# Value sums over all keys in three fp32r passes, a ring of four inputs, and small operations moved between engines

**Profiler page.** The page is one execution under the profiler, slowest core; times in us unless marked ns, Lnnn a source line. Parts: engine busy times, 40 slices in busy tenths (PEclk is TensorE's granted clock), DMA queues, the critical chain, the costliest instruction groups (busy, mean ns, idle before and its releaser), DMA issues.

```text
span 604.1 us, 12425 instructions
## 1 busy us (share of the span) xinstructions
PE 502.7 (83%) x3016; PEld 389.1 (64%) x3016; DVE 457.8 (76%) x2249; ACT 360.4 (60%) x868; POOL 337.1 (56%) x370
## 2 busy tenths in 40 slices
PE   9699999999999999999985569979888178877730
PEld 6577786777867877778763248868666166756530
DVE  4778888888888888888989448957766188888880
ACT  3567887676666675676652116757665077777730
POOL 1020236565465654665666762777777437767775
PEclk9999999999999999999998669989999678897755
DMA  6800000110001000110001564554332145455310
GB/s 173 263 9 2 1 8 30 37 33 23 24 32 38 28 22 24 37 38 22 28 32 34 131 153 116 150 151 131 100 100 61 34 115 150 137 141 149 102 42 0
DMA packets 54676, 43.83 MB, mean 73 GB/s; under 512 B 10825, under 2 KB 48409, under 8 KB 54608
## 3 DMA queue, kind: packets, MB, share of 16 engines
q1 hardware_dynamic: 44240, 25.44, 16.1%
q0 software_dynamic: 9216, 17.07, 8.7%
q10 hardware_dynamic: 1152, 0.54, 0.4%
HBM read 22.73 MB, written 22.35 MB: 75 GB/s over the span
## 4 chain that ended last, share of the span: by engine, by line
PE 51%; DVE 12%; issue 11%; SPq 9%; POOL 7%; DMA 4%; ACT 3%; ACTq 1%; POOLq 0%; DVEq 0%
PE value_sum L572 9%; PE turned L552 8%; POOL partial_rows L459 5%; PE scores L472 4%; PE scores L474 4%; PE scores L473 4%; SPq L349 4%; SPq L356 3%; DMA partial_rows<-row_out,row_in 3%; PE work L581 3%; PE scores L711 2%; POOL out_dram L459 2%; DVE raw_max L991 2%; PE value_sum L472 2%; PE value_sum L474 2%
## 5 line engine op out<-in xcount | busy, mean ns | idle before, releaser
L423 POOL DMA_INDIRECT routed_rows<-x,place x128 | 124.2, 970 | 62.2 <-issue 34.5
L459 POOL DMA_INDIRECT out_dram<-row_out,row_in x80 | 78.6, 983 | 44.7 <-issue 24.0
L459 POOL DMA_INDIRECT partial_rows<-row_out,row_in x80 | 78.6, 983 | 37.9 <-issue 21.0
L775 ACT ACTIVATE probs<-scores,minus_max 128x1024 f32<-128x1024 f32 x64 | 71.6, 1119 | 29.9 <-DVE minus_max L993 29.6
L991 DVE TENSOR_REDUCE raw_max<-scores 128x1 f32<-128x1024 f32 x64 | 78.1, 1220 | 11.9 <-PE scores L474 11.6
L786 ACT COPY pT<-turned 128x512 f32<-128x512 f32 x64 | 37.4, 584 | 69.5 <-PE turned L552 69.0
L893 ACT ACTIVATE actT<-turned,g_cols 128x128 f32<-128x128 f32 x160 | 60.2, 456 | 29.9 <-PE turned L725 28.2
L552 PE MATMUL turned<-ident,probs 128*128 128x128 f32 x512 | 66.6, 273 | 3.7 <-ACT probs L775 3.7
L552 PEld LDWEIGHTS turned<-ident,probs 128*128 128x128 f32 x512 | 59.1, 141 | 13.6 <-ACT probs L775 6.5
L397 POOL TENSOR_TENSOR rstd<-var,minus_half 128x4 f32<-128x4 f32 x16 | 16.6, 1040 | 84.9 <-DVE var L1023 84.9
L883 ACT ACTIVATE normed<-scores,row_rstd 128x128 f32<-128x128 f32 x160 | 45.4, 371 | 30.7 <-DVE row_rstd L1292 30.7
(11 more groups left out here) (231 smaller groups left out, 1170.8 us busy)
## 6 DMA issues: line engine op xcount, KB each, us to landing
row_in<-routed_rows SPq DMA_DIRECT2D x160, 66.0 KB
partial_in<-partial_rows SPq DMA_DIRECT2D x80, 64.0 KB
x_tok<-in_L_attn_x_dram SPq DMA_DIRECT2D x8, 512.0 KB, 4.4
routed_rows<-x,place POOLq DMA_INDIRECT x128, 2.3
routed_rows<-pad_row SPq DMA_DIRECT2D x24, 66.0 KB, 3.3
partial_rows<-row_out,row_in POOLq DMA_INDIRECT x80
out_dram<-row_out,row_in POOLq DMA_INDIRECT x80
partial_rows<-pad_row SPq DMA_DIRECT2D x16, 64.0 KB
```

Source lines behind the costliest of these rows:

```text
L423: pool.indirect_dma_start(routed[s], bass.IndirectOffsetOnAxis(ap=place[rows_buffer(C)][:, t, s:s + 1], axis=0), x1[rows_buffer(C)][:, t, ...
L459: pool.indirect_dma_start(target, bass.IndirectOffsetOnAxis(ap=index, axis=0), row_out[g % OUT_BUFFERS][:, t, :], None, bounds_check=size ...
L775: act.activation(probs[s % 2][:], scores[s % 2][:].rearrange("p a b -> p (a b)"), ACT.Exp, bias=minus_max[:, s % 2:s % 2 + 1], accum_out=t ...
```

**Timings so far.**

- median of 3 runs: 606.63 us (605.0 to 854.67)
- profiled execution, its own time: 605.89 us
- its span: 604.1 us
- mean granted TensorE clock: 0.915
- TensorE busy: 502.7 us (83%)
- VectorE busy: 457.8 us (76%)
- ScalarE busy: 360.4 us (60%)
- GpSimd busy: 337.1 us (56%)

**Reference program.**

```python
scores = jnp.einsum('bqd,bkd->bqk', q, k) * scaling
attn = jax.nn.softmax(scores, axis=-1)
out = jnp.einsum('bqk,bkd->bqd', attn, v)
x = _layernorm(x + (out @ w_out.T + b_out))
logits = x @ Wr + br
topk_w, topk_idx = jax.lax.top_k(softmax(logits), 2)      # weights then divided by their sum
h = gelu(_layernorm(x @ W1[e] + b1[e]) * g1[e] + be1[e])
y = sum over the two experts of topk_w * (h @ W2[e] + b2[e])
return _layernorm(x + y)
```

**Modification.** The value sums take three fp32r passes for all eight key tiles, so the high and low parts of inputs and transposed probabilities are kept for all of them. The four-buffer ring of inputs makes room for that. The two operations that turn the maximum into the exponential's bias go from VectorE to ScalarE (there was one on VectorE), the logits, the token numbers and the conversion of places go to GpSimd, and the gates are computed with fewer operations on VectorE. TensorE does five fewer warm-up products, and skips some waits in the first batch element.

```diff
-            x_tok = [sb1(f"x_tok{i}", [P, TILES, D]) for i in range(NB)]
+            x_tok = [sb1(f"x_tok{i}", [P, TILES, D]) for i in range(INPUTS)] * (NB // INPUTS)
-            x_hi = [sb1(f"x_hi{i}", [P, KH, D], F32R) for i in range(2)]
-            x_lo = [sb1(f"x_lo{i}", [P, KH, D], F32R) for i in range(2)]
-            pT = [[sb1(f"pT{i}_{h}", [P, KH, CW], F32R if h else F32) for h in range(2)] for i in range(2)]
-            pT_lo = [sb1(f"pT_lo{i}", [P, KH, CW], F32R) for i in range(2)]
+            x_hi = [sb1(f"x_hi{i}", [P, KT, D], F32R) for i in range(2)]
+            x_lo = [sb1(f"x_lo{i}", [P, KT, D], F32R) for i in range(2)]
+            pT = [sb1(f"pT{i}", [P, KT, CW], F32R) for i in range(2)]
+            pT_lo = [sb1(f"pT_lo{i}", [P, KT, CW], F32R) for i in range(2)]
...
 # SyncE
-            for n in range(2, NB):
+            for n in range(2, INPUTS):
                 sp.wait_ge(x_in[n - 2], 16)
                 sp.dma_start(x_tok[n][:], x_v[n]).then_inc(x_in[n], 16)
...
+            for n in range(INPUTS, NB):
+                sp.wait_ge(proj_filled, PROJECTIONS * (n - INPUTS) + 2)
+                sp.wait_ge(x_lo_ready, n - INPUTS + 1)
+                sp.wait_ge(res_ready, 4 * (n - INPUTS) + 4)
+                sp.dma_start(x_tok[n][:], x_v[n]).then_inc(x_in[n], 16)
...
 # GpSimd
             def scale(C):
...
+                wait(pool, mask_ready, C)
+                pool.tensor_tensor(logits[:, :, 0:E], summed[:, :, D:DE],
+                                   rstd[:, c, :].rearrange("p (t a) -> p t a", a=1).to_broadcast([P, CHUNK, E]),
+                                   ALU.mult).then_inc(logits_ready, 1)
+                pool.wait_ge(logits_ready, 2 * C + 1)
+                pool.tensor_tensor(logits[:, :, 0:E], logits[:, :, 0:E],
+                                   br_bc[:].rearrange("p (a e) -> p a e", a=1).to_broadcast([P, CHUNK, E]),
+                                   ALU.add).then_inc(logits_ready, 1)
...
             def low_inputs(n):
                 pool.wait_ge(x_hi_ready, n + 1)
-                pool.tensor_tensor(x_lo[n % 2][:], x_tok[n][:, KH:KT, :], x_hi[n % 2][:].bitcast(F32),
+                pool.tensor_tensor(x_lo[n % 2][:], x_tok[n][:], x_hi[n % 2][:].bitcast(F32),
                                    ALU.subtract).then_inc(x_lo_ready, 1)
+            def addresses(C):
+                b, n, c = rows_buffer(C), C // 2, C % 2
+                pool.wait_ge(x1_ready, C + 1)
+                pool.iota(x1[b][:, :, TOKEN:TOKEN + 1].bitcast(I32), [[1, CHUNK], [0, 1]], base=n * S + CHUNK * c,
+                          channel_multiplier=TILES).then_inc(addresses_ready, 1)
+                pool.wait_ge(place_ready, C + 1)
+                if b == c:
+                    for s in range(2):
+                        wait(pool, scattered[s][c], 16 * CHUNK * (C // 2))
+                pool.tensor_copy(place[b][:], place_f[:]).then_inc(addresses_ready, 1)
+                pool.tensor_copy(x1[b][:, :, PLACE:PLACE + 1].bitcast(U32), place_f[:, :, 1:2])\
+                    .then_inc(addresses_ready, 1)
...
 # TensorE
             def turn(s):
                 pe.wait_ge(probs_ready, s + 1)
+                wait(pe, pT_ready, s)
                 for h in range(2):
-                    wait(pe, pT_ready[h], s)
...
             def weigh(C, r):
...
                 for k in (2 * r, 2 * r + 1):
-                    h, i = k // KH, k % KH
-                    ends = dict(start=(k == 0), stop=(k == KT - 1))
-                    if h:
-                        mm = three_passes(value_sum[:], x_hi[n % 2][:, i, :], x_lo[n % 2][:, i, :],
-                                          pT[c][h][:, i, :], pT_lo[c][:, i, :], **ends)
-                    else:
-                        mm = pe.matmul(value_sum[:], x_tok[n][:, k, :], pT[c][h][:, i, :], **ends)
+                    mm = three_passes(value_sum[:], x_hi[n % 2][:, k, :], x_lo[n % 2][:, k, :],
+                                      pT[c][:, k, :], pT_lo[c][:, k, :], start=(k == 0), stop=(k == KT - 1))
...
             def route_step(n, j, C, projecting):
                 r = j % CHUNK
-                if r == 3:
+                if r == 3 or C < 2:
                     return
...
             pe.wait_ge(warm_ready, 1)
-            for _ in range(10):
+            for _ in range(8):
                 pe.matmul(scores[1][:, 0, :], warm_rows[:, 0:P], warm_rows[:], start=True, stop=True)
             products_setup(0)
-            for _ in range(6):
+            for _ in range(3):
...
 # ScalarE
-                act.copy(x_hi[n % 2][:], x_tok[n][:, KH:KT, :]).then_inc(x_hi_ready, 1)
+                act.copy(x_hi[n % 2][:], x_tok[n][:]).then_inc(x_hi_ready, 1)
             def exponent(s):
...
+                act.wait_ge(shift_ready, n + 1)
                 act.wait_ge(max_ready, s + 1)
+                act.activation(biased_max[:, b:b + 1], raw_max[:, b:b + 1], ACT.Identity, bias=added,
+                               scale=-1.0).then_inc(bias_made, 1)
+                act.wait_ge(bias_made, 2 * s + 1)
+                act.activation(minus_max[:, b:b + 1], biased_max[:, b:b + 1], ACT.Identity, bias=added,
+                               scale=-1.0).then_inc(bias_made, 1)
                 wait(act, turned_ready, 2 * (s - 1))
+                act.wait_ge(bias_made, 2 * s + 2)
...
 # VectorE
             def low_turned(s):
...
-                dve.wait_ge(pT_hi_ready, s + 1)
+                dve.wait_ge(pT_hi_ready, 2 * s + 2)
                 dve.tensor_tensor(pT_lo[c][:, :, r * P:(r + 1) * P],
-                                  turned[:, 1, :].rearrange("p (k q) -> p k q", k=KH),
-                                  pT[c][1][:, :, r * P:(r + 1) * P].bitcast(F32),
-                                  ALU.subtract).then_inc(pT_ready[1], 1)
+                                  turned[:].rearrange("p h (k q) -> p (h k) q", k=KH),
+                                  pT[c][:, :, r * P:(r + 1) * P].bitcast(F32),
+                                  ALU.subtract).then_inc(pT_ready, 1)
             def maximum(s):
...
-                dve.scalar_tensor_tensor(out=minus_max[:, b:b + 1], in0=raw_max[:, b:b + 1],
-                                         scalar=shift_q[n % 2][:, j:j + 1], in1=shift_q[n % 2][:, j:j + 1],
-                                         op0=ALU.subtract, op1=ALU.add).then_inc(max_ready, 1)
...
             def pick_experts(C):
-                (logits = summed * rstd, then + br; top two kept in a tile of their own; top_f = copy of top_i)
+                (logits come from GpSimd; the top values stand behind them in the same tile; top_i compared directly)
             def place_rows(C):
-                (gates: sum, reciprocal, product, sum, maximum with 1e-9, reciprocal, product; three copies)
+                (gates: sum, sum of the two, max(1e-9 * sum, sum of the two), reciprocal, product; no copies)
```

More of the change, by code:

```diff
@@ L55, in post_ln_moe_layer @@
     PROJECTIONS = 5
+    INPUTS = 4
     DE = D + E
     EX = E + 2
-    assert D == P and H == P and TILES == 2 * CHUNK and NB % 2 == 0 and NB >= 4
+    assert D == P and H == P and TILES == 2 * CHUNK and NB % INPUTS == 0
     SCALE = float(D) ** -0.5
@@ L165, in post_ln_moe_layer @@
             summed = sb1("summed", [P, CHUNK, DE])
-            logits = sb1("logits", [P, CHUNK, E])
-            top = sb1("top", [P, CHUNK, 8])
+            logits = sb1("logits", [P, CHUNK, E + 8])
             top_i = sb1("top_i", [P, CHUNK, 8], U32)
-            top_f = sb1("top_f", [P, CHUNK, 2])
             picked_h = sb1("picked_h", [P, CHUNK + 1, 2, E], BF16)
@@ L174, in post_ln_moe_layer @@
             gate_sum = sb1("gate_sum", [P, 4, CHUNK])
-            gate_p = sb1("gate_p", [P, CHUNK, 2])
             rank = sb1("rank", [P, CHUNK, 2, E])
@@ L223, in post_ln_moe_layer @@
         pT_hi_ready = sem("pT_hi_ready")
-        pT_ready = [sem(f"pT_ready{h}") for h in range(2)]
+        pT_ready = sem("pT_ready")
         x_in = [sem(f"x_in{i}") for i in range(NB)]
@@ L236, in post_ln_moe_layer @@
         dve_chain = sem("dve_chain")
+        gates_ready, addresses_ready = sem("gates_ready"), sem("addresses_ready")
+        shift_ready, bias_made = sem("shift_ready"), sem("bias_made")
         query_consts_in, warm_ready = sem("query_consts_in"), sem("warm_ready")
@@ L395, in scale @@
                 c = C % 2
-                pool.wait_ge(var_ready, C + 1)
+                pool.wait_ge(var_ready, 2 * C + 1)
                 pool.tensor_tensor(rstd[:, c, :], var[:, c, :], minus_half[:], ALU.pow).then_inc(rstd_ready, 1)
                 pool.wait_ge(rstd_ready, 2 * C + 1)
+                pool.wait_ge(var_ready, 2 * C + 2)
                 pool.tensor_tensor(shift[:, c, :], minus_mean[:, c, :], rstd[:, c, :], ALU.mult).then_inc(rstd_ready, 1)
+                wait(pool, mask_ready, C)
[6 more added lines that the diff above has]
+                                   ALU.add).then_inc(logits_ready, 1)
             def residual(C):
```

(108 more changed lines are left out.)

5 lines of the change are left out of this document (3 added, 2 removed).

**Effect.** The edit cost 2.8% of the run time.

The changed kernel takes 623.01 us (median of 6 runs, 621.67 to 625.13); the kernel before took 606.66 us beside it. The ratio is 1.028, with a 95% interval of 1.0256 to 1.0303: slower by 16 us, where 593.5 us had been forecast. One execution of the kernel before took 854.67 us and is not in the ratio.

A forecast was written before the change was run, and what follows sets the result against it. The prediction took TensorE to bound the changed stage. From 606.6 us it took 11 (value sums), 1 (prologue) and 2 (dropped waits, shorter chains), and added 1 (new waits): 593.6; it predicted 593.5 us, range 586 to 602.

The forecast's parts named there:

- TensorE bounds the stage, so its own work counts: Changed stage, 100 to 200 us: TensorE, busy 97.41 of 100 us, limits; work leaving VectorE is worth little by itself.
- 11 us off TensorE: Value sums: replacing 64 fp32 products by three fp32r passes each saves 0.175 us apiece, 11 us on TensorE.
- VectorE's net is about 0.1 us less per tile, so it doesn't overtake TensorE: VectorE per query tile: 0.5 us more for the low part, 0.229 and some 0.4 us less; TensorE needs about 4.5.
- The next tile's scores cover a path to the exponential that is 0.2 to 0.3 us longer: Maximum to exponential: two small ScalarE operations add 0.2 to 0.3 us, hidden by scores computed one tile ahead.
- Prologue, 1 us: Start of the kernel: two and three fewer warm-up products save up to 1.6 us, counted as 1.
- Another 2 us from dropped waits and from shorter VectorE chains behind the last sum, less 1 for new waits: First batch and after the last sum: about 2 us saved; new waits for low-part halves and GpSimd's logits cost about 1.
- The strongest way to the other side: VectorE late in two routing tiles per chunk, TensorE waiting about 1.5 us in 16 chunks: about 618 us; slower-by-over-2% chance 0.05.

**Why the prediction was wrong.**

**Main cause.** Three fp32r passes for all keys need high and low parts of all operands, and TensorE waits longer on the engines that make them than the passes save it. With the new sums and the ring of four inputs alone, the kernel took 628.3 us against 606.4: TensorE's listed waits in the attention stage rose from 11.3 to 31.3 us, its time on the value sums fell by 7. With everything but the sums, ring included, the kernel took 607.1 us. The changed kernel took 623.0 us. Between the first and the last copy of the value sums to SBUF the three needed 289.4, 275.1 and 287.5 us, and the kernel before 271.8, so beside the new sums the operations moved off VectorE win about 2 us back there. (The 275.1 us come from an execution of 609.8 us, the slowest of its ten.)

**"TensorE bounds the stage, so its own work counts": true of the kernel before, not of the one after.** TensorE was busy 97.4 of 100 us before and 91.0 after, at full clock both times, and its waits in the attention stage went from 11.3 to 29.0 us. VectorE had been busy 87.7 of the same 100 us, one short step behind.

**11 us off TensorE: mis-sized.** It was 64 fp32 products at 0.857 us less three passes at 0.23 us each. Back to back these rows hold. But by the busy time of the instructions on the value sums between 52 and 340 us (60 of the 64 products), 104.4 us became 97.5: 7 us, not 11. A pair of products was busy 1.88 us in fp32 and 1.64 us in six passes, which start 0.247 us apart in the mean and not 0.23. With its operands' preparation cut back (low part of the probabilities for half of the keys, low part of the inputs for one key tile of eight, the bias of the exponential as one VectorE operation) the kernel took 599.0 us, 7.7 us less than before; 2.6 us of that came before the first copy of the value sums.

**"VectorE's net is about 0.1 us less per tile, so it doesn't overtake TensorE": the step that failed.** The sizes read from the trace were right: the low part took 1.219 us, forecast 1.2. Between the first and the last copy of the value sums VectorE's work nevertheless rose from 234.7 to 245.6 us, 3.91 to 4.09 us per tile of 60. The sum had left out GpSimd: its subtraction for the low parts of the inputs grew too, from 1.30 to 2.39 us, and in six of the eight batch elements it stretched one of VectorE's small operations from 0.15 to over 2 us. Operations stretched by over 0.05 us beyond the median of their line add up to 14.2 us there, 3.2 before, which is the whole rise of 11.0 us; without it VectorE's net would have been about nothing instead of 0.1 us less per tile. With that subtraction cut short the kernel took 616.0 us, 7.1 us less.

**A net of busy time was the wrong measure besides.** VectorE's average load stayed below TensorE's period in both kernels. What counts is when each result is handed on: VectorE takes its work in order, and the doubled low part of the probabilities stands before the low parts of the projections, for which the attention and rank products on TensorE waited 14.0 us, 4.3 us before. With that low part back to 512 elements these waits were 5.6 us and the kernel took 615.6 us, 7.4 us less.

**"The next tile's scores cover a path to the exponential that is 0.2 to 0.3 us longer": wrong in both halves.** From the maximum's end to the exponential's start it was 0.30 us before and 0.90 us after in the median, 0.75 us at the least, so the path grew by 0.46 to 0.6 us. With the bias back on VectorE as one operation the kernel took 613.9 us, 9.1 us less, 2.9 of them before the first copy of the value sums, though VectorE then had more to do. ScalarE's queue was what the prediction had not followed: the two small operations delay the exponential and the casts behind it, and VectorE waited 18.8 us for these casts, 3.0 before and 2.1 with the bias back. With the old sums, all moved operations together, these two among them, cost nothing that can be measured (607.1 us), though VectorE waited 23.2 us for the casts there too. VectorE was busy 82.6 of 100 us there and 88.5 in the changed kernel; that this slack is what hid the wait was not tested.

**Prologue, 1 us: mostly not there.** The warm-up products did take 1.6 us less, but the first exponential started only 0.3 us earlier, since a VectorE operation that took 0.44 us at this place before took 1.98 beside GpSimd's subtraction.

**Another 2 us from dropped waits and from shorter VectorE chains behind the last sum, less 1 for new waits: not there.** The first copy of the value sums came at 51.7 us, 51.8 before, and from the last one to the end it took 282.3 us, 280.5 before. With the old sums, all this together gave 607.1 us against 606.4.

**The strongest way to the other side came nearest, with a mechanism that was right in part.** It named VectorE late with a 1.2 us subtraction that the next transposes must wait for, TensorE waiting about 1.5 us per chunk, and 618 us. Measured were about 1.1 us of added wait per chunk (17.7 us over 16 chunks) and 623 us. But the trace lists no transpose that waited for that subtraction: the transposes waited for the exponential (11.1 us), and the attention and rank products waited behind the subtraction (14.0 us). This case named neither GpSimd's subtraction nor the two operations on ScalarE; taken away alone, they gave 7.1 and 9.1 us back. Slower by over 2% was given a chance of 0.05.

What is left open: the three costs were each removed alone and all together, not in pairs. That they add up (23.6 and 24.1 us) was measured. Two of them were removed by leaving out low parts that the sums need, so no run shows a gain from the new sums with all their operands. The bias on ScalarE was not tried by itself with the old sums, where other moved operations may hide its cost.

**What to carry to other kernels.**

Splitting an operand into high and low parts is paid by the engines that make the parts; add their time in each stage to the sum, GpSimd's too, before counting TensorE's gain. When the second engine is nearly as busy as the first (87.7 and 97.4 of 100 us here), follow one period in order through all queues: whose result waits behind the operation that grew? And before moving small operations to another engine, see which long operation of that engine's queue they push back.

**What the runs showed of the hardware.**

A VectorE operation on 4 elements per partition lasted 0.15 us alone and up to 2.39 us while GpSimd subtracted two SBUF tiles; the two ended within 0.1 us of each other. An operation with one SBUF tensor input (`shift_q`, 8 elements) was held as well, 1.98 us instead of the 0.23 us it takes where GpSimd does nothing. The doubled low part itself, which reads one operand from PSUM, was not held: 15 of its 64 overlapped a two-input operation of GpSimd and took 1.21 to 1.22 us.

A product of 128x128 by 128x512 in fp32 took 0.857 us back to back at full clock, one fp32r pass 0.23 us.

The ScalarE operations that make the bias take 0.30 us for one element per partition, where VectorE's one took 0.23. By the Trainium skill, page "ScalarE: Activation LUTs", section "What ACT_TABLE_LOAD costs", an activation with a per-partition bias costs about 280 ns plus 0.833 ns per element; the trace of the changed kernel agrees (means of 295 and 300 ns for one element).
